# Layer 3's attention: centred output weights, squares on ScalarE and the residual added on GpSimd

## What was changed

The output weights of layer 3 are centred on chip: VectorE sums each row of 128 in layer 2, ahead of its router, and GpSimd adds the negative mean, ahead of layer 3's keys. The product then has mean zero. ScalarE squares it with a sum over the row (the variance), GpSimd adds epsilon and takes the power, VectorE scales the product by the root and the gain in one operation, and GpSimd adds the result to X. VectorE takes X's statistics one tile later than before. TensorE's wait for a free bank is now for the scaled product. The tiles O6 and O2 go; OQ, OV, OM and EPS come.

```diff
@@ -531,6 +534,7 @@
                 if l == 2:
                     pe.wait_ge(xts_ready, E)
                     pe.wait_ge(e_mul, UP2)
+                    pe.wait_ge(wo_centred, 1)
                 if l == 3:
                     pe.wait_ge(e_mul, SLOT0[3])
                 w0 = 3072 if l < 3 else 384
@@ -618,7 +622,9 @@
                 def project(t, ph, hf):
                     u, par = t * H + hf, ph % 2
                     acc = PS[:, 6 + par, 0:D]
-                    if hf == 0:
+                    if hf == 0 and l == 2:
+                        wait(pe, o_scaled, t - 1)
+                    elif hf == 0:
 
                         wait_from(pe, stats_done, T * (2 * l + 1), t - 1)
                     pe.wait_ge(pte_ready, u0 + u + 1)
@@ -1046,6 +1052,12 @@
                     m = rows_of(l, 4)
                     A(PT[0:m, 4, :], PS[0:m, 5, 0:P], ACT.Copy).then_inc(pte_last, 1)
 
+                def o_square(t, par):
+
+                    act.wait_ge(out_ready, t0 + t + 1)
+                    wait(act, o_rstd, t - 1)
+                    A(OQ[:, :], PS[:, 6 + par, 0:D], ACT.Square, scale=float(D ** -0.5), accum_out=OV[:, par, :]).then_inc(o_var, 1)
+
                 def expo(t, ph, hf):
                     u = t * H + hf
                     act.wait_ge(sub_ready, u0 + u + 1)
@@ -1071,6 +1083,8 @@
                             x_out(t + 1, nxt)
                         if hf == 0 and not (isinstance(t, int) and t >= T - 2):
                             x_norm(t + 2, ph % 2)
+                        if l == 2 and hf == 0 and not (isinstance(t, int) and t <= lag):
+                            o_square(t - lag - 1, before_by(l, ph, lag + 1) % 2)
                         if l == 3 and (hf == 1 or first) and not last(t) and not (first and hf == 1):
                             q_out(t + 1, nxt)
                         if hf:
@@ -1082,8 +1096,12 @@
                 for t in range(T - lag, T):
                     for hf in range(H):
                         p_out(t, hf)
+                        if l == 2 and hf == 0:
+                            o_square(t - 1, (t - 1) % 2)
                         for j in keys_between(l, t, hf):
                             keys(l + 1, j)
+                if l == 2:
+                    o_square(T - 1, 1)
 
             def front(l):
                 if l == 3:
@@ -1251,6 +1269,9 @@
                     pool.wait_ge(vb_zero, l + 1)
                 if l == 2:
                     pool.wait_ge(vb_ready, BLOCKS0[2])
+                    pool.wait_ge(wo_mean, 1)
+                    wo = AW[:, 3072:4096].rearrange("p (c d) -> p c d", d=D)
+                    g.tensor_tensor(wo, wo, OM[:, :].unsqueeze(2).to_broadcast([P, 8, D]), ALU.add).then_inc(wo_centred, 1)
                     g.tensor_copy(KV[:, :, B * NK:B * NK + 1], null_k.unsqueeze(1).to_broadcast([P, 8, 1])).then_inc(null_in, 1)
                     pool.wait_ge(mask_made, 2)
                     pool.wait_ge(p_ev, PREP0[2] + CHUNKS[2])
@@ -1311,19 +1332,32 @@
 
                 def o_pow(t, par):
 
+                    pool.wait_ge(o_var, t + 1)
+                    g.tensor_tensor(OE[:, par, :], OV[:, par, :], EPS[:, :], ALU.add).then_inc(o_eps, 1)
                     pool.wait_ge(o_eps, t + 1)
                     g.tensor_tensor(OR[:, par, :], OE[:, par, :], NH[:, 0:1], ALU.pow).then_inc(o_rstd, 1)
+
+                def o_add(t, par):
+
+                    pool.wait_ge(o_scaled, t + 1)
+                    g.tensor_tensor(X[:, at(t, 1), :].rearrange("p a d -> p (a d)"), X[:, at(t, 1), :].rearrange("p a d -> p (a d)"),
+                                    OT[:, par, :], ALU.add).then_inc(upd_done, 1)
 
                 def body(t, ph):
                     if l == 2 and not (isinstance(t, int) and t <= lag):
                         o_pow(t - lag - 1, (ph + 1) % 2)
+                    if l == 2 and not (isinstance(t, int) and t <= lag + 1):
+                        o_add(t - lag - 2, ph % 2)
                     for hf in range(H):
                         normalise(t, ph, hf)
                 in_groups(pool, l, body)
+                if l == 2:
+                    o_add(T - lag - 2, (T - lag - 2) % 2)
                 powers(2 * l + 1, 0)
                 if l == 2:
                     for t in range(T - lag - 1, T):
                         o_pow(t, t % 2)
+                        o_add(t, t % 2)
 
             def experts0():
 
@@ -1571,20 +1606,12 @@
                     if l != 2:
                         v.tensor_tensor(X[:, t, :], X[:, t, :], o, ALU.add).then_inc(upd_done, 1)
                     else:
-                        v.bn_stats(O6[:, par, :], o)
-                        dve.drain()
-                        v.bn_aggr(O2[:, par, :], O6[:, par, :]).then_inc(o_chain, 1)
-                        dve.wait_ge(o_chain, 2 * t + 1)
-                        v.tensor_scalar(OE[:, par, :], O2[:, par, 1:2], LN_EPS, None, ALU.add).then_inc(o_eps, 1)
-                        v.scalar_tensor_tensor(out=OT[:, par, :], in0=o, scalar=O2[:, par, 0:1], in1=g_out,
-                                               op0=ALU.subtract, op1=ALU.mult).then_inc(o_chain, 1)
+                        dve.wait_ge(o_rstd, t + 1)
+                        wait(dve, upd_done, t0 + t - 1)
+                        v.scalar_tensor_tensor(out=OT[:, par, :], in0=o, scalar=OR[:, par, 0:1], in1=g_out,
+                                               op0=ALU.mult, op1=ALU.mult).then_inc(o_scaled, 1)
 
                 def end_update(t, par):
-                    if l == 2:
-                        dve.wait_ge(o_rstd, t + 1)
-                        dve.wait_ge(o_chain, 2 * t + 2)
-                        v.scalar_tensor_tensor(out=X[:, t, :], in0=OT[:, par, :], scalar=OR[:, par, 0:1], in1=X[:, t, :],
-                                               op0=ALU.mult, op1=ALU.add).then_inc(upd_done, 1)
                     dve.wait_ge(upd_done, t0 + t + 1)
                     stats(t)
 
@@ -1601,10 +1628,12 @@
                             total(*before_)
                         shift(t, ph, hf)
                         if l == 2 and hf == H - 1 and updating:
-                            end_update(done, before_by(l, ph, lag + 1) % 2)
+                            begin_update(done, before_by(l, ph, lag + 1) % 2)
                         if hf or not first:
                             invert(*before_)
-                        if hf == 0 and updating:
+                        if l == 2 and hf == H - 1 and updating and not (isinstance(t, int) and done < 1):
+                            end_update(done - 1, ph % 2)
+                        if l != 2 and hf == 0 and updating:
                             begin_update(done, before_by(l, ph, lag + 1) % 2)
                         if l != 2 and hf == H - 1 and updating:
                             end_update(done, before_by(l, ph, lag + 1) % 2)
@@ -1612,6 +1641,8 @@
                 total(T - 1, GROUP[l] - 1, H - 1)
                 invert(T - 1, GROUP[l] - 1, H - 1)
                 variances(2 * l + 1, 0)
+                if l == 2:
+                    end_update(T - lag - 2, 0)
                 for t in range(T - lag - 1, T):
                     begin_update(t, t % 2)
                     end_update(t, t % 2)
@@ -1944,6 +1975,12 @@
                 attention(l)
                 variances(2 * l + 1, 1)
                 front(l, 1)
+                if l == 1:
+
+                    dve.wait_ge(aw_in[2], 16)
+                    v.tensor_reduce(OM[:, :], AW[:, 3072:4096].rearrange("p (c d) -> p c d", d=D), AX.X, ALU.add).then_inc(wo_sum, 1)
+                    dve.wait_ge(wo_sum, 1)
+                    v.tensor_scalar(OM[:, :], OM[:, :], -1.0 / D, None, ALU.mult).then_inc(wo_mean, 1)
                 router(l)
                 if l == 1:
                     residual()
```

More of the change, by code:

```diff
@@ L168, in fused_decoder_kernel @@
         OT = sb("OT", [P, 2, D])
-        O6 = sb("O6", [P, 2, 6])
-        O2 = sb("O2", [P, 2, 2])
+        OQ = sb("OQ", [P, D])
+        OV = sb("OV", [P, 2, 1])
         OR = sb("OR", [P, 2, 1])
         OE = sb("OE", [P, 2, 1])
+        OM = sb("OM", [P, 8])
+        EPS = sb("EPS", [P, 1])
         GS = sb("GS", [P, 2, 512])
@@ L228, in fused_decoder_kernel @@
         pte_last = sem("pte_last")
-        o_chain, o_eps, o_rstd = sem("o_chain"), sem("o_eps"), sem("o_rstd")
+        o_var, o_eps, o_rstd, o_scaled = sem("o_var"), sem("o_eps"), sem("o_rstd"), sem("o_scaled")
+        wo_sum, wo_mean, wo_centred = sem("wo_sum"), sem("wo_mean"), sem("wo_centred")
         zero_made, slots_clear, r_idx, scattered = sem("zero_made"), sem("slots_clear"), sem("r_idx"), sem("scattered")
@@ L1430, in _ @@
             g.memset(XS[:, 0, :, :], 0.0).then_inc(xs_blank, 1)
+            g.memset(EPS[:, :], LN_EPS).then_inc(nh_made, 1)
             g.memset(NH[:, :], -0.5).then_inc(nh_made, 1)
-            pool.wait_ge(nh_made, 1)
+            pool.wait_ge(nh_made, 2)
             pool.wait_ge(const_in, 80)
```

## What the kernel has to compute

```python
def layer_norm(t, g, eps=1e-05):
    mean = jnp.mean(t, axis=-1, keepdims=True)
    var = jnp.mean((t - mean) ** 2, axis=-1, keepdims=True)
    return (t - mean) * jax.lax.rsqrt(var + eps) * g
...
x = layer_norm(x, g_norm)
q = x @ Wq
...
sim = jnp.einsum('bhid,bhjd->bhij', q, k)
...
attn = jax.nn.softmax(sim.astype(jnp.float32), axis=-1).astype(sim.dtype)
out = jnp.einsum('bhij,bhjd->bhid', attn, v)
out = out.transpose(0, 2, 1, 3).reshape(b, -1, INNER)
out = out @ Wout
return layer_norm(out, g_out)
...
x = x + _L2_xattn_ref(_layernorm(x, axis=-1), ctx_768, ...)
```

## Where the time went without the edit

| what | value |
|---|---|
| median of 3 runs (lowest, highest) | 1014.75 us (1014.53, 1021.38) |
| the profiled execution, its span | 1017.43 us, 1015.5 us |
| mean granted TensorE clock | 0.894 |
| busy over the span: TensorE, VectorE, ScalarE, GpSimd | 81%, 58%, 44%, 38% |
| GpSimd, normalisation of 128x624 (L1310) | mean 1231 ns |
| GpSimd, power of 128x1 (L1315) | mean 542 ns |
| VectorE, largest of 128x624 (L1538) | mean 793 ns |
| TensorE, 128x128 product with VW (L630), 10 a half | mean 285 ns each |

### Its profile

One profiled execution on the slowest core, in us unless ns is written; L12 is line 12 of the kernel. 1 busy time (PEld: TensorE's weight loads), 2 busy tenths in 40 slices (PEclk: granted clock), 3 DMA queues, 4 the chain that ended last, 5 costly groups with the idle time before them and its releaser, 6 DMA issues.

```text
span 1015.5 us, 16572 instructions
## 1 busy us (share of the span) xinstructions
PE 824.3 (81%) x5138; PEld 672.1 (66%) x5142; DVE 588.1 (58%) x1482; ACT 443.1 (44%) x1053; POOL 389.1 (38%) x385
## 2 busy tenths in 40 slices
PE   5989998899978967469939887579979985199991
PEld 2668876899966754236717666457757765199991
DVE  3158885354517966212269999633458985555544
ACT  3665553666635534223625453122346651044430
POOL 1324443111112374726624444510324441367751
PEclk9799997999999985879969999789959997599996
DMA  8520000000003000124320000000020004121114
GB/s 297 178 83 1 0 1 1 1 0 0 1 10 147 1 1 21 45 67 151 98 93 2 0 0 1 0 1 1 0 94 1 1 2 135 21 32 32 46 38 136
DMA packets 32281, 44.12 MB, mean 43 GB/s; under 512 B 3826, under 2 KB 24596, under 8 KB 31458
## 3 DMA queue, kind: packets, MB, share of 16 engines
q1 hardware_dynamic: 27618, 35.38, 10.9%
q0 software_dynamic: 4608, 8.02, 3.2%
HBM read 29.61 MB, written 15.25 MB: 44 GB/s over the span
## 4 chain that ended last, share of the span: by engine, by line
PE 54%; issue 16%; DVE 13%; POOL 7%; ACT 5%; DMA 2%; another core or an unknown queue 1%; DVEq 0%; SPq 0%; POOLq 0%; ACTq 0%
PE PS L630 7%; PE PS L908 5%; PE PS L552 4%; PE PS L601 4%; PE PS L764 3%; PE PS L610 3%; POOL slots L1411 2%; PE PS L518 2%; POOL PR L1310 2%; PE PS L891 2%; PE PS L892 2%; PE PS L893 2%; PE PS L743 2%; PE PS L744 2%; PE PS L742 2%
## 5 line engine op out<-in xcount | busy, mean ns | idle before, releaser
L1310 POOL TENSOR_TENSOR PR<-PR,RI 128x616 f32<-128x616 f32 (+1 forms) x112 | 136.8, 1221 | 245.8 <-DVE RI L1566 245.8
L630 PE MATMUL PS<-VW,PT 128*128 128x128 f32 (+5 forms) x1120 | 155.6, 287 | 26.4 <-DVE ST L1522 16.7
L630 PEld LDWEIGHTS PS<-VW,PT 128*128 128x128 f32 (+2 forms) x1120 | 137.8, 196 | 48.6 <-issue 18.9
L1538 DVE TENSOR_REDUCE MX<-PS 128x8 f32<-128x616 f32 (+1 forms) x112 | 88.9, 794 | 72.3 <-PE PS L601 59.9
L1045 ACT ACTIVATE PT<-PS 128x512 f32<-128x512 f32 x112 | 66.7, 596 | 144.4 <-PE PS L615 144.4
L601 PE MATMUL PS<-G,XTB 128*128 (+3 forms) x320 | 100.9, 440 | 3.2 <-DVE PR L1549 3.0
L1899 DVE TENSOR_TENSOR HS<-PS,GS 128x384 f32<-128x384 f32 (+2 forms) x80 | 42.4, 529 | 102.5 <-ACT GS L1179 102.3
L1555 DVE TENSOR_REDUCE RS<-PR 128x8 f32<-128x616 f32 (+1 forms) x112 | 88.7, 792 | 10.0 <-ACT PR L1053 6.3
L1053 ACT ACTIVATE PR<-PR 128x616 f32<-128x616 f32 (+1 forms) x112 | 80.9, 723 | 27.3 <-DVE PR L1549 20.4
L601 PEld LDWEIGHTS PS<-G,XTB 128*128 128x128 f32 x320 | 55.5, 194 | 44.0 <-issue 41.8
L1801 DVE SCALAR_TENSOR_TENSOR HS<-PS,W,GS 128x128 f32<-128x128 f32 x144 | 41.6, 345 | 56.8 <-ACT GS L1118 56.8
(11 more groups left out here) (254 smaller groups left out, 1799.3 us busy)
## 6 DMA issues: line engine op xcount, KB each, us to landing
made<-XS SPq DMA_DIRECT2D x2, 2048.0 KB, 21.5
AW<-in_aw SPq DMA_DIRECT2D x2, 2048.0 KB, 7.6
RW<-made SPq DMA_DIRECT2D x16, 256.0 KB, 4.9
WS<-in_ew SPq DMA_DIRECT2D x8, 384.0 KB, 3.2
WK<-in_ew SPq DMA_DIRECT2D x3, 768.0 KB, 5.7
WG<-in_ew SPq DMA_DIRECT2D x3, 768.0 KB, 8.2
slots<-XS SPq DMA_DIRECT2D x1, 2064.0 KB, 14.2
XS<-slots SPq DMA_DIRECT2D x8, 258.0 KB, 3.0
```

Of the source, the lines that this page charges most:

```text
L630: op = mm(acc, PT[0:m, c, :], VW[0:m, batch_of(t), hf * 5 + c, :], start=(hf == 0 and c == 0), stop=end)
L1310: g.tensor_tensor(p, p, RI[:, q, :].unsqueeze(2).to_broadcast([P, 8, KEYS[l]]), ALU.mult).then_inc(prob_ready, 1)
L1538: v.tensor_reduce(mx, scored(q), AX.X, ALU.max).then_inc(max_ready, 1)
```

## Forecast, written ahead of the run

VectorE was taken to set the pace of layer 3's attention, 6.79 us a tile, with TensorE's bound near. 1014.75 - 9.8 (loop) - 0.5 (tail) + 1.7 (layer 2's router) = 1006.2 us; predicted 1006 us, range 1001 to 1014 us.

## On the chip

Run time went down by 0.72%.

The changed kernel took 1008.74 us (median of 20 runs, 1002.41 to 1016.67) beside 1016.33 us for the kernel before on the same chips (20 runs, 1010.95 to 1021.38; the first three of them had the median of 1014.75 us). The ratio is 0.9928 with a 95% interval of 0.9906 to 0.9949: 7.3 us less (1016.33 x 0.0072), between 5.2 and 9.6 us. The profiled execution has a span of 1007.7 us beside 1015.5 us.

A forecast was written before the change was run, and what follows sets the result against it.

The forecast's parts named there:

- The loop: Layer 3's attention loop: 0.75 us less in each of 13 tiles, 9.8 us less in all.
- The ceiling of 1.1 us: Layer 3's loop: statistics, aggregate and epsilon 0.6 us, residual update 0.49 us off VectorE, 1.1 us a tile at most.
- The reason for taking less: Layer 3's loop: GpSimd's reciprocal root comes about when VectorE wants it, and TensorE's bound is near; 0.75 us taken.
- The tail: After layer 3's loop: GpSimd's addition lengthens each hop, but squares and powers run ahead under VectorE's normalisations; 0.5 us less.
- Layer 2's router: GpSimd's centring starts TensorE's key products some 4 us later, ahead of the router's sums; the scatter comes 1.7 us later.
- VectorE's reduction falls into its wait for the gates: Layer 2, ahead of the router: VectorE's row sums for the centring fit into time it spends waiting.
- The sum: Whole kernel: 1014.75 us less 9.8 (loop), less 0.5 (tail), plus 1.7 (router) makes 1006.2 us.

## Looking back

### Why the prediction was right, and where it missed

The main cause of the 7.3 us is that VectorE, whose own work sets the pace of layer 3's attention loop, lost about 1.1 us of that work in each tile, of which 0.85 us shorten the tile. The loop went from 102.70 to 91.69 us. With idle statistics of the same size put back on VectorE, which hold no bank and feed nobody, it was 101.36 us again and the kernel took 1.0003 of the time before. With the bank released early in the kernel before, and VectorE's work left alone, the loop stayed at 102.71 us.

**The loop.** The forecast was 0.75 us for each of 13 tiles, 9.8 us; it is 11.01 us, 0.85 us a tile. The ceiling of 1.1 us was read rightly: statistics, aggregate and epsilon 0.64 us, residual 0.49 us. The reason for taking less was right too. GpSimd's power ends 0.04 us before VectorE's difference does, and VectorE seems to pay for it in a small gap: from the start of the difference to the start of the scaling it is 0.86 us (583.72 to 584.58), where 0.71 us passed from that difference to the next operation in the kernel before (594.39 to 595.10). No run tests that gap by itself.

The size was off because the forecast had read one tile of the kernel before, 6.79 us, and every second one takes 7.08 us, 6.93 us on average. There VectorE starts the largest of the second half 0.40 us after its reciprocal and not 0.12 us; the timeline of the kernel before shows it, and no run shows why:

```profile
585.89 0.80 DVE L1538 TENSOR_REDUCE MX<-PS 128x8 f32<-128x624 f32 x1
...
589.06 0.20 DVE L1566 RECIPROCAL RI<-RS 128x8 f32<-128x8 f32 x1
589.46 0.81 DVE L1538 TENSOR_REDUCE MX<-PS 128x8 f32<-128x624 f32 x1 [0.20 <-issue]
...
592.97 0.80 DVE L1538 TENSOR_REDUCE MX<-PS 128x8 f32<-128x624 f32 x1
```

The forecast's 6.79 less 0.75 is 6.04 us, and the changed tile takes 6.09 us: its new length was met to 0.05 us. The 0.14 us between 6.93 and 6.79, 1.9 us in 13 tiles, had not been counted, and the 0.05 us take 0.7 us of that back.

With the residual alone put back on VectorE a tile was 6.42 us, not 6.09; the variance is the larger part, 0.74 us where it was put back. The Trainium skill, Perfetto Trace Analysis, section "Optimizing Scalar/DVE Operations", says that moving work off a saturated VectorE may help, but that between VectorE and GpSimd it might not, as they share a port. Here it did: the residual on GpSimd is worth 0.33 us a tile.

**The tail.** The forecast was 0.5 us less; this step missed. In the profiled run the tail is 0.48 us longer, and in other executions of the same loop it is 25.4 to 27.5 us, beside 25.68 us before. The tail's length goes with the granted clock in it: 25.43 us at 0.79, 26.16 us at 0.72, 27.39 us at 0.66. Between these values the tail at the clock of before (0.77) would be about 25.6 us, an estimate: the change gains next to nothing there, and at a clock of 0.65 the tail is 27.50 us, 1.8 us longer than before. The forecast had left the clock out. Whether the change itself lowers it is not shown.

**Layer 2's router.** The forecast was 1.7 us later: TensorE's key products start about 4 us later and delay the router's sums. The size is near, 2.24 us, but the mechanism was wrong. The key products started 2.2 us later against the last scaling (9.18 us after it before, 11.42 us now), because GpSimd waited only 0.48 us for the row means, and TensorE still waited 2.62 us for VectorE ahead of the sums. What came late was VectorE. A small operation of it with two inputs from SBUF (SM<-SM, 128x16) couldn't finish until GpSimd's 4.96 us addition to the keys had, and the centring, 1.90 us and a wait, had pushed that addition back. The operation takes 2.96 us and ends 0.03 us after the addition; in the kernel before it takes 0.72 us and ends 0.03 us after it as well. With the centring moved after the scatter, the two operations on SM took 0.92 us, not 3.17 us, and the stage was 24.18 us, not 26.43 us. The Trainium skill, SBUF — State Buffer, section "SBUF: two separate sides", describes this as "an **exclusive lock**, not a bandwidth split": a GpSimd operation that reads SBUF and a VectorE operation with two SBUF inputs exclude each other for a whole instruction. By that rule the row of the kernel before already tells it (0.92 us for two operations that end 0.23 us after GpSimd's), and the trace agrees; the forecast had not read it. That VectorE's reduction falls into its wait for the gates was right: it ended at 373.46, the gates came at 377.88.

**The sum.** 8.6 us less were forecast, 7.3 us measured and 7.8 us in the profiled pair. A loop that gave 1.2 us more, a router that took 0.5 us more, a tail that took 0.5 us where 0.5 us less were forecast, and 1.2 us between scatter and layer 3 that nothing had announced and no run explains, nearly cancel. That the sum came so near is partly luck. The time of 1008.74 us lies within 1001 to 1014 us, 2.5 us over the 1006.2 us of the sum; 1.6 us of these are its base, as the three runs of the kernel before had a median of 1014.75 us and the twenty have 1016.33 us.

### What to carry to other kernels

Find the engine whose busy slots fill the period of a loop, and count what a change takes off that engine alone; to test it, put idle work of the same size back on it where it holds nothing. A wait in each round, or a share that rises to 95%, is no such evidence: TensorE's wait of 1.22 us moved elsewhere when the bank was released early, and the tile kept its length. Read two or three tiles before you take one for the period. When new work goes on GpSimd, look which VectorE operations with two SBUF inputs will then meet a long GpSimd operation; put it where VectorE is waiting for something else. After the scatter the centring cost this router nothing.

### What the hardware showed that was not expected

- VectorE's two 128x16 operations on SM end 0.23 to 0.24 us after the long GpSimd addition in the kernel before, the changed one and the one with the centring moved (379.84 after 379.61, 381.05 after 380.81, 378.83 after 378.59). It is the first of them that waits, 0.03 us beyond the addition's end; the second takes 0.17 us. They wait in the middle of a record: 3.17 us of "busy" are mostly waiting.
- It isn't only operations with two inputs. The four scalings with one 128x128 input (L1553) take 3.81 us beside a GpSimd memset of 2.85 us; the median of one such scaling is 0.34 us, the longest 3.04 us. The record of the 128x1024 reduction behind them ends at 373.46 too, 0.07 us after the memset. Its 2.78 us are hardly its own length: from the 0.79 us of a 128x624 reduction, 1.3 us is an estimate for it.
- TensorE's granted clock falls at the end of the loop, after its first long wait there, 1.98 us for ScalarE's transposed probabilities in the changed kernel and 2.49 us in the kernel before. In the changed kernel the granted clock is 0.95 from 618 to 623 us, 0.50 from 623 to 628 us, which is the level of 1.2 GHz, and 0.87 in the next five, and ten matmuls of the product with VW take 2.50 us (625.47) where they take 1.38 us at full clock (585.12). How long it stays low differs between executions of one kernel: the tail's mean is 0.72 in one and 0.66 in another, 1.2 us apart. The 20 executions of the changed kernel show the same of the whole: from 1002.41 us at a mean clock of 0.899 to 1016.67 us at 0.883.
- A ScalarE square of 128x128 with a sum over the row is two records, 0.29 us and 0.22 us for reading the accumulator. On GpSimd the 128x1 addition takes 0.19 us, the power of the same size 0.55 us, and the 128x128 addition 0.46 us.
